# Attention in a graph kernel: the running maximum of nine rows by one reduce instead of four elementwise maxima

### What is the reference?

```python
# h: layer norm and relu of the third layer's output, (3125, 16)
w_m = (edge_attr @ W_msg + b_msg).reshape(E, 16, 16)
w_a = (edge_attr @ W_attn + b_attn).reshape(E, 16, 16)
h_src = h[src][:, :, None]
e1 = w_m * h_src
e2 = w_a * h_src
seg_max = segment_max(e2, dst)
ex = exp(e2 - seg_max[dst])
denom = segment_sum(ex, dst)
ft = segment_sum(e1 * ex / denom[dst], dst)
out = x + ft.sum(axis=1)
```

### What does the change do?

Four VectorE operations, the maxima of slots 0 to 3 with 4 to 7, of the halves of that, of the two rows left, and of the result with slot 8, become one `tensor_reduce` over slots 0 to 8. It reads the 2304 numbers of the nine `e2` rows with the slot as the innermost index, and writes the 256 maxima into slot 8 of the next step. Its rows lie 2048 bytes apart, so each of the nine numbers of one maximum is 2048 bytes from the one before it. The buffer `best` goes, and the count of chained operations in a step drops from 4 to 1. The subtraction that follows is as it was.

```diff
-        best = s.sb("best", [P, HALF, C2])
...
                     dve.wait_ge(w_used, k * 4 + (4 * SETS + 4))
-                    grid = best[:].rearrange("p r (i j) -> p r i j", i=D)
-                    c.step(dve.tensor_tensor(grid, e2(k, 0, HALF), e2(k, HALF, CHUNK), ALU.max))
-                    c.step(dve.tensor_tensor(best[:, 0:2], best[:, 0:2], best[:, 2:4], ALU.max))
-                    c.step(dve.tensor_tensor(best[:, 0], best[:, 0], best[:, 1], ALU.max))
                     top = e2(k + 1, CHUNK, CHUNK + 1)
-                    c.step(dve.tensor_tensor(top, grid[:, 0:1], e2(k, CHUNK, CHUNK + 1), ALU.max))
                     all_slots = e2(k, 0, CHUNK + 1)
+                    c.step(dve.tensor_reduce(top.rearrange("p r i j -> p (r i) j"), all_slots.rearrange("p r i j -> p i j r"), AX.X, ALU.max))
                     dve.tensor_tensor(all_slots, all_slots, top.broadcast_to([P, CHUNK + 1, D, D]), ALU.subtract).then_inc(subbed, 1)
...
-ATT_STEPS = 4
+ATT_STEPS = 1
```

### Where does the old version spend its time?

How to read it: one execution, slowest core, us unless ns; L and a number is a source line. 1 busy time by engine, 2 the same in 40 slices (tenths; PEclk the granted TensorE clock), 3 DMA queues, 4 the chain that set the end, 5 groups by cost and what they waited for, 6 DMA issues and landing times. The chain is left out here.

```text
span 3918.3 us, 58493 instructions
## 1 busy us (share of the span) xinstructions
PE 2727.3 (70%) x16334; PEld 1504.8 (38%) x16392; DVE 2745.0 (70%) x4558; ACT 1017.3 (26%) x1877; POOL 2510.4 (64%) x2433
## 2 busy tenths in 40 slices
PE   0008687925988888888884477777777777777773
PEld 0007577813554555454542133323333333333331
DVE  6529633214666666666664699999999999999994
ACT  3405444102332223222221122222222222222220
POOL 4040144437777777777774788888888877777752
PEclk9999977757999999999997688888888888888887
DMA  7100010036666666666662110011111001010110
GB/s 265 31 9 0 17 44 8 8 31 147 169 173 167 171 173 168 167 171 169 166 175 61 29 15 16 16 16 16 16 16 16 16 15 16 15 16 15 16 21 2
DMA packets 154106, 272.55 MB, mean 70 GB/s; under 512 B 82849, under 2 KB 101778, under 8 KB 152483
## 3 DMA queue, kind: packets, MB, share of 16 engines
q0 software_dynamic: 98784, 237.54, 25.3%
q1 hardware_dynamic: 53579, 18.26, 2.1%
q10 hardware_dynamic: 1688, 16.01, 1.0%
HBM read 245.69 MB, written 26.75 MB: 70 GB/s over the span
## 5 line engine op out<-in xcount | busy, mean ns | idle before, releaser
L1686 POOL DMA_INDIRECT att_hs<-h_table,att_ids x896 | 1139.0, 1271 | 273.0 <-issue 267.9
L1323 POOL DMA_INDIRECT shf_rows<-sheaf_table,shf_ids x896 | 890.6, 994 | 299.5 <-issue 290.7
L1730 PE MATMUL att_sum_ps<-att_e,all_const 128*128 x1808 | 968.3, 686 | 131.3 <-DVE att_sum_ps L1866 131.3
L1373 PE MATMUL shf_sum_ps<-shf_rows,shf_spread_msg 128*128 x1792 | 712.3, 532 | 2.8 <-DVE shf_spread_msg L1524 2.8
L1730 PEld LDWEIGHTS att_sum_ps<-att_e,all_const 128*128 128x128 f32 x1808 | 388.7, 221 | 630.9 <-issue 614.8
L1884 DVE TENSOR_TENSOR att_e<-att_w_ps,att_hs 128x1024 f32 x448 | 526.2, 1217 | 37.4 <-issue 37.4
L1796 ACT ACTIVATE att_e<-att_e x224 | 248.2, 1155 | 985.1 <-DVE att_e L1906 985.1
L1722 PE MATMUL att_w_ps<-att_w,att_ea_t 128*128 128x512 bf16 x839 | 256.9, 411 | 278.0 <-DVE att_e L1884 272.7
L1373 PEld LDWEIGHTS shf_sum_ps<-shf_rows,shf_spread_msg 128*128 128x128 f32 x1792 | 328.7, 199 | 219.8 <-issue 64.2
L1906 DVE TENSOR_TENSOR att_e<-att_e x112 | 286.5, 2558 | 3.9
L1503 DVE TENSOR_TENSOR shf_prod<-shf_v_sb,shf_own 128x256 f32 x112 | 47.7, 426 | 340.8 <-ACT shf_squares L1461 339.4
(11 more groups left out here) (348 smaller groups left out, 3484.4 us busy)
## 6 DMA issues: line engine op xcount, KB each, us to landing
ea_parts<-early_ea_parts ACTq DMA_DIRECT2D x11, 1420.0 KB
shf_rows<-sheaf_table,shf_ids POOLq DMA_INDIRECT x896
att_hs<-h_table,att_ids POOLq DMA_INDIRECT x896, 2.4
early_ea<-in_edge_attr SPq DMA_DIRECT2D x11, 568.0 KB, 10.5
sheaf_table<-n_hot SPq DMA_DIRECT2D x25, 204.0 KB, 1.9
chunk_lists<-off_no_lists SPq DMA_DIRECT2D x2, 972.0 KB
shf_flat<-chunk_lists POOLq DMA_DIRECT2D x2, 972.0 KB, 5.7
att_flat<-chunk_lists POOLq DMA_DIRECT2D x2, 972.0 KB, 5.5
```

Source lines behind the costliest of these rows:

```text
L1323: pool.indirect_dma_start(rows[:, q, e, :], None, g.table_d[:], bass.IndirectOffsetOnAxis(ids[:, q, e:e + 1], 0)).then_inc(gathered[q % 2] ...
L1373: mm = pe.matmul(sum_ps[:, 0:C_NODE - C_IOTA], spread_msg[:, b, t].rearrange("p l d -> p (l d)"), rows[:, bass.ds(k % SETS, 1), t, 2 * D + ...
L1686: pool.indirect_dma_start(hs[:, q, e, :], None, g.h_d[:], bass.IndirectOffsetOnAxis(ids[:, q, e:e + 1], 0)).then_inc(gathered[q % 2], 16)
L1730: mm = pe.matmul(sum_ps[:], g.const[:, C_EYE:C_EYE + P], slots(k + 3, r, r + 1).rearrange("p r i a j -> p (r i a j)"), start=False, stop=F ...
```

### What were the times without the change?

| | |
|---|---|
| median of 3 runs | 3915.52 us |
| profiled execution, its own time | 3919.98 us |
| its span | 3918.3 us |
| VectorE (DVE) busy in the span | 2745.0 us (70%) |
| TensorE (PE) matmuls busy | 2727.3 us (70%) |
| GpSimd (POOL) busy | 2510.4 us (64%) |
| ScalarE (ACT) busy | 1017.3 us (26%) |
| the attention's maxima run | from 2217.8 to 3854.5 us |

### Did it help?

The edit cost 3.0% of the run time.

The kernel after took 4031.07 us (4029.26 to 4034.98, 4 runs), the kernel before 3915.52 us: slower, with a ratio of 1.0296 (95% interval 1.0284 to 1.0309), or 115.55 us more. The forecast was 4013 us, 18 us too low; the forecast's range was 3980 to 4080 us.

What follows compares the result with a forecast made beforehand. VectorE was taken to bound the attention, with GpSimd nearly as full. Replacing 3.16 us by 4.03 us (3.98 reduce, 0.05 to the subtraction) adds 0.87 us in each of 112 steps, 97 us: 4013 us, range 3980 to 4080 us.

Steps and rivals of the forecast that it cites:

- The bound: Attention: VectorE, busy 373.68 of 400 us, sets the pace; step changes reach the end, gains only until GpSimd binds.
- The main cause: Maxima stretch of each step: one strided reduce replaces 3.16 us with 4.03 us, 0.87 us more, 97 us over 112 steps.
- The size of the reduce: New reduce in each step: 2304 numbers at the strided 1.66 ns plus 0.15 us, 3.98 us.
- The rival on the other side: New reduce: slot stride free, 2.55 us, 0.56 us saved a step, about 3855 us; faster by over 0.2% had chance 0.12.
- The dearer rival: New reduce: far stride costs two cycles of about 1.04 ns a number, 4.94 us, time near 4120 us; no own chance.
- GpSimd freer: GpSimd's gathers: one-input reduces probably hold them up less than two-input maxima; brings nothing with VectorE as the bound.

### Why was the prediction right, and which term it mis-sized?

**The bound, right.** It was said that VectorE sets the pace of the attention and that whatever it gains or loses in a step reaches the end. VectorE's operations and waits grew by 115.8 us, the stretch from the first step's maxima to the last step's by 115.0 us in the profiles, and the time by 115.55 us. It held the other way too: with a reduce that reads 2304 neighbouring zeros, and so leaves out the maximum, the kernel took 3869.65 us, and VectorE's rows account for that within 2 us.

**The main cause, right.** The forecast priced the new reduce as one over strided numbers, dearer than the four maxima and their waits. The kernel is slower because one reduce whose nine numbers lie 2048 bytes apart takes 4.093 us in each of 112 steps, while the four elementwise maxima took 2.77 us and their waits for each other 0.35 us. The distance is what makes it slow, shown by changing it alone, in kernels that leave out the true maximum and reduce the first 2304 numbers of the buffer instead: with nine numbers 8 bytes apart the reduce took 2.548 us and the kernel 3865.23 us, with nine numbers 16 bytes apart 4.299 us and 4069.55 us. Without the price of the distance the change would have been a small gain: with a reduce over neighbouring zeros the kernel's time was 0.9883 of before, some 45 us less. The maxima before read rows of 16 neighbouring numbers and paid nothing for the slots' distance: 0.69 us for 512 results and 1.22 us for 1024 are 1.04 ns a result and some 0.16 us for the start, and each result takes in two numbers. The Trainium skill, "SBUF — State Buffer", section "Door 1: The DMA port swizzle (why `[64,N]` ≈ `[32,N]`)", says that each access that crosses to a new 16-byte line pays a penalty and that two hits in a line absorb it. By that rule, the runs agree: two numbers to a line at 8 bytes, 2.548 us, and one at 16 bytes, 4.299 us. A plain limit on the step between 8 and 16 bytes would fit them as well. The same place lets fp32 stride for free up to four numbers; if that means a step of four, the run at 16 bytes contradicts it, and the measurement decides.

**The size of the reduce, short by 0.11 us.** The forecast took the small strided reduces' 1.66 ns a number, from 128 and 256 numbers that lie 64 bytes apart, and came to 3.98 us; it was 4.093 us, 1.71 ns a number. Over all steps the stretch that was replaced took 3.15 us in the mean, and 0.03 us pass from the reduce to the subtraction; that is 0.98 us a step and not 0.87, 12 of the missing 18 us. This is the term that was mis-sized. A line through two small operations was drawn nine times as far as its last point. With the distance of 64 bytes kept in the long reduce it was 4.05 us, so 0.04 us are due to the distance beyond 64 bytes and 0.07 us come with the long strided reduce as such. Why stays open: a reduce of neighbours with the same 256 short groups took 2.548 us, as the small reduces of neighbours (1.04 ns a number and 0.15 us) had given.

**Idle time at the tiles' starts and ends, not foreseen.** 3.1 us more ahead of the maxima's first operation and 3.3 us more ahead of the small reduce that ends a tile are the other 6 us. The forecast had no term for it. It may be address work that the shorter operations covered, but no run shows that.

**The rival on the other side, rightly held unlikely, its size nearly right.** It was said that if the slots' distance cost nothing the time would be about 3855 us, with GpSimd just short of binding. With the reduce over neighbouring zeros it was 3869.65 us, 13 us of it from idle time that this form adds before the subtraction; GpSimd's operations and issue then filled 377 to 395 of 400 us. The dearer rival, 2 x 1.04 ns a number and 4120 us, didn't come.

**GpSimd freer, right.** It was expected that reduces hold up GpSimd's gathers less than maxima with two inputs do, and that this brings nothing. The gathers' groups before:

```profile
L1686 POOL DMA_INDIRECT att_hs<-h_table,att_ids x896 | 1139.0, 1271 | 273.0 <-issue 267.9
...
L1682 POOL DMA_INDIRECT att_ea<-ea_parts,att_ids x112 | 133.0, 1188 | 69.0 <-ACT att_ids L1775 38.1
```

and after:

```profile
L1685 POOL DMA_INDIRECT att_hs<-h_table,att_ids x896 | 1079.7, 1205 | 273.2 <-issue 272.9
...
L1681 POOL DMA_INDIRECT att_ea<-ea_parts,att_ids x112 | 107.6, 960 | 258.2 <-ACT att_ids L1774 237.2
```

The mean gather of a source row fell from 1271 to 1205 ns, and the idle time ahead of each, 273.0 us / 896 = 0.30 us, stayed. It brought nothing: at the gather of the edges' attributes GpSimd's idle time on the ids that ScalarE hands out grew from 38.1 to 237.2 us.

### What carries over to other kernels?

Before a chain of elementwise maxima or sums is folded into one reduce, look at how far apart the numbers of one result lie: in these runs a reduce over 2304 fp32 numbers paid 1.04 ns a number with them 4 or 8 bytes apart and 1.69 to 1.80 ns with them 16, 64 or 2048 bytes apart (with 0.15 us taken off for the start). Here the fold could have saved 3.12 - 2.55 = 0.57 us a step, and the distance cost 4.09 - 2.55 = 1.54 us. An elementwise tree whose innermost dimension is neighbouring numbers read the same far slots at 1.04 ns a result, and each result took in two numbers. Where the engine is the bound, price both forms from rows of the same kind of access, and take the price per number from the longest such row that there is.

### What did the runs show of the hardware that was not expected?

A step of 16 bytes is dearer than one of 64 or 2048: 4.299, 4.052 and 4.093 us for 2304 numbers each. No run tells why, and it stays open.

GpSimd's gathers are held up by VectorE's operations with two inputs in SBUF, but not by the reduce. These gathers take their row numbers from SBUF (`att_ids`). GpSimd's timeline of the kernel after:

```profile
3112.36 0.95 POOL L1685 DMA_INDIRECT att_hs<-h_table,att_ids  x1 [0.30 <-issue]
3113.61 0.94 POOL L1685 DMA_INDIRECT att_hs<-h_table,att_ids  x1 [0.30 <-issue]
3114.86 0.95 POOL L1685 DMA_INDIRECT att_hs<-h_table,att_ids  x1 [0.30 <-issue]
3116.11 0.95 POOL L1685 DMA_INDIRECT att_hs<-h_table,att_ids  x1 [0.30 <-issue]
3117.36 2.42 POOL L1685 DMA_INDIRECT att_hs<-h_table,att_ids  x1 [0.30 <-issue]
```

and VectorE's beside it:

```profile
3112.27 4.10 DVE L1900 TENSOR_REDUCE att_e<-att_e  x1 [0.39 <-DVE att_e L1923]
3116.40 2.56 DVE L1901 TENSOR_TENSOR att_e<-att_e  x1
3118.88 0.29 DVE L1870 TENSOR_SCALAR att_ratio<-att_sums_all 128x256 f32 x1
```

Three gathers inside the reduce take 0.94 to 0.95 us, and so does the one that starts just before its end. The one that starts at 3117.36, inside the subtraction, takes 2.42 us: it ends at 3119.78, 0.90 us after VectorE's next operation starts (3118.88), about as if it had begun only when the subtraction was over. It is so over the whole stage: of the gathers that the timeline shows singly from 2220 to 3800 us, the 201 that fit into a reduce took 0.94 to 0.96 us, and the 139 that would have fitted into a product or subtraction with both inputs in SBUF took 1.83 to 2.57 us. The 175 within products with one input in PSUM took 0.94 to 0.95 us. In the kernel before, 25 gathers that would have fitted into the first maximum took 1.82 to 2.00 us.

The Trainium skill, "SBUF — State Buffer", section "Who interferes with whom", has `tensor_reduce` never contend on trn2, and the trace agrees: 0.94 to 0.95 us. The same section tells of a probe in which `tensor_tensor` did not stall descriptor generation, and infers the reason from the ports; the gathers here, which read SBUF, do wait for it, 2.42 us in place of 0.94, and for them the measurement decides.
